# Loading x whole ahead of the adjacency chunks, in place of eight column parts between them

### What does this kernel compute?

```python
deg = jnp.clip(jnp.sum(adj, axis=1, keepdims=True) + 1.0, 1.0, None)
h_neigh = (adj @ X + X) / deg                  # X: 8192 x 64
z = jnp.concatenate([X, h_neigh], axis=1) @ W + b
out = jax.nn.relu(z)
out = out / jnp.maximum(jnp.linalg.norm(out, axis=1, keepdims=True), L2_EPS)
x = _layernorm(x + out, axis=-1)
```

### Which lines change?

One DMA loads x in whole rows of 16 KB ahead of the loop over the chunks, and TensorE waits for it once, before its first chunk. The eight loads, their semaphores and their waits are gone.

```diff
-        x_landed = [sem(f"x_landed{i}") for i in range(X_PARTS)]
+        x_landed = sem("x_landed")
...
+            sp.dma_start(x_sb[:, :, :], x[:, :, :]).then_inc(x_landed, 16)
             for c in CHUNKS:
-                if c.group == 0 and c.first % PART == 0:
-                    i = c.first // PART
-                    blocks = slice(i * PART, (i + 1) * PART)
-                    sp.dma_start(x_sb[:, blocks, :], x[:, blocks, :]).then_inc(x_landed[i], 16)
                 if c.index >= SLOTS:
...
             pe.wait_ge(consts_set, CONSTS)
+            pe.wait_ge(x_landed, 16)
             for c in CHUNKS:
-                if c.group == 0 and c.first % PART == 0:
-                    pe.wait_ge(x_landed[c.first // PART], 16)
                 if c.group == 1 and c.number == 0:
```

### What did one profiled run look like?

The page is one execution under the profiler, slowest core; times in us unless marked ns, Lnnn a source line. Parts: engine busy times, 40 slices in busy tenths (PEclk is TensorE's granted clock), DMA queues, the critical chain, the costliest instruction groups (busy, mean ns, idle before and its releaser), DMA issues.

```text
span 127.5 us, 2195 instructions; the slowest of 8 cores (122.3 to 127.5 us)
## 1 busy us (share of the span) xinstructions
PE 96.5 (76%) x744; PEld 48.4 (38%) x744; DVE 73.0 (57%) x89; ACT 21.8 (17%) x59; POOL 1.0 (1%) x9
## 2 busy tenths in 40 slices
PE   0059998898695793997967899897785779799900
PEld 0013285345153340543432374662221222398900
DVE  2004367067382680771934596996995779763552
ACT  0220003112011030110310114150021200104240
POOL 3000000000000000000000000000000000000000
PEclk9999999999999999589999999999999999999998
DMA  2899998999999999999999999999999999994110
GB/s 55 198 282 372 393 257 219 332 294 332 352 316 250 269 294 375 372 263 345 300 309 332 317 338 320 334 304 337 352 316 320 307 299 322 274 389 174 39 72 10
DMA packets 13403, 36.12 MB, mean 283 GB/s; under 512 B 1616, under 2 KB 2384, under 8 KB 13392
## 3 DMA queue, kind: packets, MB, share of 16 engines
q1 hardware_dynamic: 13104, 35.69, 88.2%
q10 hardware_dynamic: 288, 0.30, 0.7%
HBM read 35.72 MB, written 0.26 MB: 282 GB/s over the span
## 4 chain that ended last, share of the span: by engine, by line
DMA 41%; SPq 39%; DVE 5%; issue 5%; PE 4%; ACT 3%; ACTq 0%; DVEq 0%
DMA ring<-adj 41%; SPq L222 31%; SPq L216 8%; PE last_ps L466 2%; PE hT_ps L455 2%; DVE sums L332 1%; DVE stats L408 1%; ACT out_sb L303 1%; ACT std L284 1%; DVE y L398 1%; ACT square L295 1%; DVE z L371 1%; PE zn_ps L537 0%; DVE moments L414 0%; ACT hT L272 0%
## 5 line engine op out<-in xcount | busy, mean ns | idle before, releaser
L455 PE MATMUL hT_ps<-ring,x_sb 128*64 128x512 f32 (+1 forms) x256 | 64.0, 589 | 23.5 <-DMA ring<-adj 22.5
L332 DVE TENSOR_TENSOR sums<-sums,ring 128x2048 f32<-128x2048 f32 (+1 forms) x28 | 56.7, 2024 | 34.6 <-DMA ring<-adj 34.1
L455 PEld LDWEIGHTS hT_ps<-ring,x_sb 128*64 128x64 f32 x256 | 16.7, 142 | 54.9 <-issue 52.9
L500 PEld LDWEIGHTS z_self_ps<-w_neigh_pair,x_pairs 128*128 128x128 f32 x64 | 8.1, 199 | 6.3 <-issue 6.3
L484 PEld LDWEIGHTS last_ps<-identity,x_sb 128*128 128x128 f32 x64 | 7.7, 191 | 6.5 <-issue 6.5
L500 PE MATMUL z_self_ps<-w_neigh_pair,x_pairs 128*128 128x128 f32 x64 | 9.8, 298 | 0.0
L466 PE MATMUL last_ps<-xw,ring 128*64 128x65 f32 x256 | 9.7, 224 | 0.1
L326 DVE TENSOR_TENSOR sums<-ring 128x1024 f32<-128x1024 f32 (+1 forms) x4 | 4.3, 1088 | 9.1 <-DMA ring<-adj 9.1
L266 ACT ACTIVATE xw<-z_self_ps 128x512 f32<-128x512 f32 x8 | 4.8, 597 | 27.2 <-PE z_self_ps L500 27.2
L466 PEld LDWEIGHTS last_ps<-xw,ring 128*64 128x64 f32 x256 | 9.0, 137 | 0.9 <-issue 0.2
L484 PE MATMUL last_ps<-identity,x_sb 128*128 128x128 f32 x64 | 9.3, 288 | 0.0
(11 more groups left out here) (42 smaller groups left out, 27.5 us busy)
## 6 DMA issues: line engine op xcount, KB each, us to landing
ring<-adj SPq DMA_DIRECT2D x32, 512.0 KB, 20.4
ring<-adj SPq DMA_DIRECT2D x32, 384.0 KB, 15.7
ring<-adj SPq DMA_DIRECT2D x14, 256.0 KB, 10.2
x_sb<-x SPq DMA_DIRECT2D x8, 256.0 KB, 20.7
ring<-adj SPq DMA_DIRECT2D x4, 128.0 KB, 11.7
out<-out_sb ACTq DMA_DIRECT2D x1, 224.0 KB, 2.0
params_sb<-params ACTq DMA_DIRECT2D x1, 64.0 KB, 4.3
out<-out_sb SPq DMA_DIRECT2D x1, 32.0 KB, 1.5
```

What stands on the lines that cost most here:

```text
L332: nc.vector.tensor_tensor(to, to, src, ALU.add).then_inc(chunk_summed, n)
L455: last = nc.tensor.matmul(hT_ps[g][half * D:(half + 1) * D, 0:c.cols], x_sb[:, j, :], ring[:, c.slot, s * c.cols:(s + 1) * c.cols], start= ...
L500: last = nc.tensor.matmul(xw_ps[:, 2 * i:2 * i + 2, :].rearrange("p j d -> p (j d)"), x_pairs[:, i, :], w_neigh_pair[:, :], start=(i == 0) ...
```

### What were the times without the change?

| what | before |
|---|---|
| time, median of 3 runs | 131.01 us (130.69 to 131.08) |
| profiled execution: span of the slowest core, from its first to its last instruction | 127.5 us (core 2; the others 122.3 to 126.5) |
| TensorE matmul busy | 96.5 us, 76% |
| VectorE busy | 73.0 us, 57% |
| ScalarE busy | 21.8 us, 17% |
| SyncE's DMA queue | 13,104 packets, 35.69 MB, 88.2% of 16 engines |
| x_sb<-x | 8 issues of 256 KB, median 20.7 us from issue to landing |
| HBM read | 35.72 MB |

### Faster or slower?

Change in run time: -3.3%.

The changed kernel takes 126.94 us at the median (125.92 to 128.29) against 131.01 before: a ratio of 0.967, with a 95% interval of 0.961 to 0.973. It is faster by some 4 us. The ratio and its interval leave out slow runs, in which the cores of one die took longer at a lower clock; the medians take them in. In the trace the slowest core's span fell from 127.5 to 124.3 us, and the eight cores, which lay between 122.3 and 127.5 us, now lie between 121.7 and 124.3.

The account below looks back on a forecast made before the run. The prediction took the one stream of transfers as the bound, with a tail of some 17 us untouched. From 131.01 us it took off 0.3 to 0.4 us, the late start costing nothing at the end: 130.6 us, range 129.0 to 132.2.

Parts of the forecast that it names:

- That TensorE and VectorE are bound by chunks landing, and that the chain runs through those landings: Before the change, hT_ps matmuls idled 22.5 us and VectorE's wide adds 34.1 us for adj chunks; 15.26 us ended at 110.06.
- the 17 us behind the second group's last landing: The tail after the second group's last chunk, some 17 us, which the change was said not to touch.
- That the last chunk lands when it did, unless the bytes move at another rate: In the transfer stream: same bytes, same queue, only the order changed, so the last chunk's landing stays unless the rate changes.
- That the 2 KB pieces may cost about 1 us, of which a third was taken: In x's loads between chunks: 315 against 320 GB/s, 1.6% of some 60 us; 0.3 to 0.4 us was taken as gain.
- That the engines start some 4 us late, work it off before 80 us and hold up no transfer: At the start: x and first chunk in at 12.1 us, backlog gone before 80 us; 28 ring slots keep transfers going.
- The way to a slower kernel that was named: Backlog lasting past the second group's end: 1 to 2 us of 4 stay, 132.5 us; slower by over 0.3% had chance 0.25.

### Why was the prediction wrong on the size?

The main cause: between the chunks, x was read 2 KB out of every 16 KB of DRAM, and while it was, a few of the 16 DMA engines of every second core fell 7 to 10 us behind the median engine. Each chunk of adj is usable only when its slowest engine has delivered. With x laid out so that the same eight loads, at the same places, read contiguous stretches, the kernel took 125.83 us against 130.13 beside it; with the rows only padded from 16 to 18 KB, 126.11 us. The whole gain is there without x ahead and without whole rows. Loading x ahead at the 16 KB step also takes the fault away (126.19 us): the fault showed only with the step and the chunks of adj around it, and the change removed both. How the reads make the lag isn't shown. They were slow and uneven, 163 ns in the mean for a packet whose median was 84, but so they were on the cores without the lag.

**That TensorE and VectorE are bound by chunks landing, and that the chain runs through those landings: right.** After the change TensorE's hT_ps matmuls still waited 23.0 us for chunks, and the end moved with the second group's last chunk, whose matmuls began at 105.71 us in place of 110.19. The end moved less, 3.2 us in the trace: the chain then runs through the third group's landings and TensorE's work on them, and the last of these landings came only 2.8 us earlier (118.0 in place of 120.8). So the 17 us behind the second group's last landing, which the prediction took as untouched, grew to 18.7. This part of the chain after shows the way (start, length, what):

```profile
102.37 11.68 DMA ring<-adj
114.18 1.33 PE last_ps L440 x32
116.41 2.33 PE last_ps L440 x71
```

**That the last chunk lands when it did, unless the bytes move at another rate: this step failed.** It took the landing of a chunk from the mean rate of 16 engines. Measured by the median share, it was nearly right: 101.7 us against 102.4. The last share moved from 110.1 to 105.6 us. The rate of a window can't show that, since the other engines fill it: from 60 to 80 us core 2 moved 320 GB/s before and 312 after. A view that was there before the change would have warned of it: on the four slowest cores the rate was 307 to 311 GB/s from 20 to 40 us, on the others 328 to 341.

**That the 2 KB pieces may cost about 1 us, of which a third was taken: mis-sized, and not for their size.** The price came from 315 against 320 GB/s on one core, and the window of the 320, 60 to 80 us, wasn't free of x: the last share of x came at 65.1 us. The loads cost far more: from the second one on, 9.2 to 11.5 us at the median engine of the eight cores, and on core 2 another 6.2 us at the last engine, where contiguous parts took 5.3 to 6.7 us and set the last engine back by 1.5 us at most. Chunks between them ran a little faster for it (50 us for 32 on core 2, 51 to 53 with contiguous parts), so not all of that reached the end. That the forecast had the right sign is partly luck: it gave x's pieces a third of 1 us, and the gain came from their step in DRAM. Packets of the same 2 KB read contiguously ahead of all chunks gave 125.42 us, so the size alone costs nothing that shows.

**That the engines start some 4 us late, work it off before 80 us and hold up no transfer: right, with the delay too small and the backlog a little longer.** The first matmul began at 14.04 us and not near 12, against 7.9 before. From 40 to 60 us TensorE was busy all the time, and its first wait for a chunk after that ended at 81.74 us, some 24 us before the second group's last chunk:

```profile
14.04 2.83 PE L429 MATMUL hT_ps<-ring,x_sb 128*64 128x512 f32 x6 [14.04 <-DMA ring<-adj]
...
81.74 0.87 PE L429 MATMUL hT_ps<-ring,x_sb 128*64 128x384 f32 x4 [0.20 <-DMA ring<-adj]
```

Meanwhile the transfers went on at 312 to 326 GB/s. The way to a slower kernel that was named, a backlog that lasts, didn't happen.

The Trainium skill, page "DMA: Bandwidth & Descriptors", section "Latency and other measured facts", gives copies between DRAM tensors whose rows lie a large power of two apart as slower, and says that padding the step by a few KiB, or a contiguous layout, restores the rate; it calls the reason, that streams in step meet on the same memory channels, an inference. Its steps begin at 512 KiB. Here a step of 16 KB was slow, at 163 ns for a packet in the mean, with 123 when padded by 2 KB and 107 contiguous; that channels are the reason no run here shows. The same page of the Trainium skill, section "Why a DMA increments its semaphore by 16 and not by 1", says that the up to 16 engines of one DMA finish independently and that only all of them together mean landed; the shares here, 100.3 to 110.1 us for one chunk, agree.

Open: which engines fall behind, and why the lag gathers on a few and stays. In both traces of the kernel before it was heavy on one core each of 0 and 1, 2 and 3, 4 and 5, 6 and 7 (0, 2, 4, 7, then 0, 3, 5, 7). The spans of its 14 runs beside the experiments say the same: the two cores of such a pair differed by 4.4 us at the median, and by over 2 us in 49 of 56 pairs, where the medians were 0.6 to 1.4 us in the changed kernel and the four others with the whole gain. One core of a pair is set back and the other gets through unharmed, though both have slow packets of x (155 to 169 ns on all eight cores); no run here explains it.

### What carries over to other kernels?

Where a kernel waits for transfers, ask when the slowest DMA engine delivers, not what all 16 move on average: a lag of 8 us on a few of them showed in the mean rate from 40 us on as less than 3% (320 against 312 GB/s, and in the other direction). A load that takes short pieces at a step such as 16 KB here (no other step but 18 KB was tried) is suspect when it runs among other traffic. Look at the spread of a transfer's shares, and at the spans of neighbouring cores; the mean of its packets against their median (163 against 84 ns here) is a weaker sign, since it was 107 to 132 against 84 in kernels without the fault. Then pad the rows, lay the pieces out contiguously, or load them before the rest. When a change moves two things at once, as order and layout here, run each alone: each of them gave the whole gain.

### What did the runs show that was not expected?

Padding the rows of x by 2 KB, with nothing else changed, was worth 4 us of 130. The lag is lasting: on core 2 it was 8.1 us at the first group's last chunk and still 7.7 at the second's (110.1 less 102.4), on the three other cores that had it 7.2 to 9.4 and still 6.6 to 7.3, though no x was loaded for the last 45 us of that. The slow reads cost only where they met the chunks: ahead of them, at the same 16 KB step and with packets of 132 ns, they made no such lag (1.5 to 4.0 us at the second group's end, as in the kernels without the fault).
